# Two VectorE sums moved ahead in the queue of an attention and expert kernel

## The diff under test

In the body of VectorE's queue, x2 moves from behind the wo product to between the zf product and the we product, and the zf sum moves from behind x2 to between the we product and the wo product. No instruction is added or taken away, and no other engine's queue is touched.

```diff
                         tt(zf[:, :], P_Q[:, :], ke_r[:, s, :], ALU.mult).then_inc(q_real, 1)
+                    if back:
+
+                        dve.wait_ge(out_mm, z + 1)
+                        dve.wait_ge(res_in[1 - k], 16 * (m + k))
+                        half = res[:, 1 - k, s * CH:(s + 1) * CH]
+                        tt(half, half, P_OUT[s][:, :], ALU.add).then_inc(x2, 1)
                     if prev:
                         after(dve, ze_lo, v)
                         dve.wait_ge(we_swapped, v + 1)
                         tt(we[:, :], P_WE[:, :], ke_r[:, 1 - s, :], ALU.mult).then_inc(e_real, 1)
+                    if att:
+                        dve.wait_ge(q_real, u + 1)
+                        dve.wait_ge(q_terms, u + 1)
+                        tt(zf[:, :], zf[:, :], qs[:, :], ALU.add).then_inc(zc, 1)
+                    if prev:
                         after(dve, zo_lo, v)
                         dve.wait_ge(wo_swapped, v + 1)
                         dve.wait_ge(ko_out, v + 1)
                         tt(wo[:, :], P_WO[:, :], ko_r[:, :], ALU.mult).then_inc(o_real, 1)
-                    if back:
-
-                        dve.wait_ge(out_mm, z + 1)
-                        dve.wait_ge(res_in[1 - k], 16 * (m + k))
-                        half = res[:, 1 - k, s * CH:(s + 1) * CH]
-                        tt(half, half, P_OUT[s][:, :], ALU.add).then_inc(x2, 1)
-                    if att:
-                        dve.wait_ge(q_real, u + 1)
-                        dve.wait_ge(q_terms, u + 1)
-                        tt(zf[:, :], zf[:, :], qs[:, :], ALU.add).then_inc(zc, 1)
```

More of the change, by code:

```diff
@@ L802, in body @@
                         tt(zf[:, :], P_Q[:, :], ke_r[:, s, :], ALU.mult).then_inc(q_real, 1)
[L803 to L810, removed]
                     if back:
@@ L816, in body @@
                         tt(half, half, P_OUT[s][:, :], ALU.add).then_inc(x2, 1)
+                    if prev:
+                        after(dve, ze_lo, v)
+                        dve.wait_ge(we_swapped, v + 1)
+                        tt(we[:, :], P_WE[:, :], ke_r[:, 1 - s, :], ALU.mult).then_inc(e_real, 1)
                     if att:
@@ L820, in body @@
                         tt(zf[:, :], zf[:, :], qs[:, :], ALU.add).then_inc(zc, 1)
+                    if prev:
+                        after(dve, zo_lo, v)
+                        dve.wait_ge(wo_swapped, v + 1)
+                        dve.wait_ge(ko_out, v + 1)
+                        tt(wo[:, :], P_WO[:, :], ko_r[:, :], ALU.mult).then_inc(o_real, 1)
                     for n in jobs_of(m, i, s, 0):
```

## What the kernel has to compute

```python
qf, kf = fft(q, axis=2), fft(k, axis=2)
corr = ifft(qf * conj(kf), axis=2).real
w, idx = top_k(corr, 9); w = softmax(w)
out = sum_i w[i] * v[min(idx[i] + pos, L - 1)]
...
x = x + attention(layernorm(x), ctx, ctx)
h = einsum('nd,krd->nkr', layernorm(x), A)
x = x + einsum('nkr,kdr->nd', h * G[:, :, None], B) * 2.0
```

## Where the time went without the edit

| what | value |
|---|---|
| median time | 1358.38 us |
| profiled execution, its own time | 1360.85 us |
| its span | 1359.0 us |
| PE busy | 1244.8 us (92%) |
| VectorE (DVE) busy | 1081.3 us (80%) |
| ScalarE (ACT) busy | 982.5 us (72%) |
| GpSimd (POOL) busy | 824.5 us (61%) |
| granted TensorE clock, mean | 0.987 |
| chain that ended last | DVE 45%, PE 23%, issue 18%, ACT 12% |
| VectorE's we product waits for ScalarE's we_s | 118.6 us, 64 times |
| TensorE's transposes of w wait for VectorE's w | 43.8 us, 60 times |

### One profiled run, no edit

One profiled execution on the slowest core, in us unless ns is written; L12 is line 12 of the kernel. 1 busy time (PEld: TensorE's weight loads), 2 busy tenths in 40 slices (PEclk: granted clock), 3 DMA queues, 4 the chain that ended last, 5 costly groups with the idle time before them and its releaser, 6 DMA issues.

```text
span 1359.0 us, 24056 instructions
## 1 busy us (share of the span) xinstructions
PE 1244.8 (92%) x6464; PEld 1031.9 (76%) x6464; DVE 1081.3 (80%) x3492; ACT 982.5 (72%) x1762; POOL 824.5 (61%) x774
## 2 busy tenths in 40 slices
PE   2559999999999999999999999999999999999998
PEld 2337788778778877878877787888778788777886
DVE  6788888888888888888788878878887887888742
ACT  6767777777777777777777777777777877877630
POOL 2656576566557656656765765676576567557620
PEclk9969999999999999999999999999999999999999
DMA  6221111101111110111111011111101111110000
GB/s 201 97 86 55 63 63 40 63 23 62 62 62 62 39 62 23 62 62 62 62 39 62 23 62 62 62 62 39 62 23 62 62 62 60 40 58 28 32 32 31
DMA packets 29438, 77.04 MB, mean 57 GB/s; under 512 B 4320, under 2 KB 4448, under 8 KB 29408
## 3 DMA queue, kind: packets, MB, share of 16 engines
q1 hardware_dynamic: 29408, 76.69, 16.1%
HBM read 59.90 MB, written 16.78 MB: 56 GB/s over the span
## 4 chain that ended last, share of the span: by engine, by line
DVE 45%; PE 23%; issue 18%; ACT 12%; DVEq 1%; DMA 0%; SPq 0%; ACTq 0%; POOL 0%; POOLq 0%
PE bank L348 7%; DVE w L714 6%; PE bank L350 6%; PE bank L349 6%; DVE rest L701 5%; DVE rest L709 5%; DVE top L696 4%; DVE next L705 4%; ACT wo_s L489 3%; ACT qs L489 3%; DVE stats L687 3%; DVE t_lo L795 3%; DVE act_in L726 2%; PE bank L467 2%; DVE w L720 2%
## 5 line engine op out<-in xcount | busy, mean ns | idle before, releaser
L348 PE MATMUL bank<-aw_hi,t_hi 128*128 128x288 f32 (+1 forms) x768 | 252.5, 329 | 1.1 <-DVE t_lo L795 1.1
L350 PE MATMUL bank<-aw_hi,t_lo 128*128 128x288 f32 (+1 forms) x768 | 252.6, 329 | 0.0
L349 PE MATMUL bank<-aw_lo,t_hi 128*128 128x288 f32 (+1 forms) x768 | 252.4, 329 | 0.0
L650 POOL TENSOR_TENSOR qs<-qs,ke_i 128x512 f32<-128x512 f32 x64 | 82.7, 1293 | 276.6 <-ACT ke_i L554 276.6
L348 PE MATMUL bank<-bt_hi,t_hi 128*128 128x512 f32 x512 | 203.1, 397 | 1.7 <-DVE t_lo L795 1.1
L350 PE MATMUL bank<-bt_hi,t_lo 128*128 128x512 f32 x512 | 203.3, 397 | 0.0
L349 PE MATMUL bank<-bt_lo,t_hi 128*128 128x512 f32 x512 | 203.2, 397 | 0.0
L348 PEld LDWEIGHTS bank<-aw_hi,t_hi 128*128 128x128 f32 x768 | 144.7, 188 | 14.2 <-issue 1.3
L349 PEld LDWEIGHTS bank<-aw_lo,t_hi 128*128 128x128 f32 x768 | 144.7, 188 | 12.9
L350 PEld LDWEIGHTS bank<-aw_hi,t_lo 128*128 128x128 f32 x768 | 144.8, 188 | 11.5
L583 ACT ACTIVATE w<-bank,neg_max 128x128 f32<-128x128 f32 x256 | 73.0, 368 | 109.4 <-DVE rest L701 109.4
(11 more groups left out here) (113 smaller groups left out, 3459.9 us busy)
## 6 DMA issues: line engine op xcount, KB each, us to landing
xa<-x SPq DMA_DIRECT2D x32, 512.0 KB, 3.2
c<-ctx SPq DMA_DIRECT2D x64, 256.0 KB, 3.4
res<-x SPq DMA_DIRECT2D x32, 512.0 KB, 3.6
out<-y SPq DMA_DIRECT2D x32, 512.0 KB, 2.9
y<-b_t SPq DMA_DIRECT2D x10, 256.0 KB, 2.6
res<-a_t SPq DMA_DIRECT2D x6, 256.0 KB, 4.1
y<-a_t SPq DMA_DIRECT2D x5, 256.0 KB, 3.4
act_in<-a_t SPq DMA_DIRECT2D x5, 256.0 KB, 4.3
```

Of the source, the lines that this page charges most:

```text
L348: nc.tensor.matmul(dst, st[0], mv_[0], start=start, stop=False)
L349: nc.tensor.matmul(dst, st[0], mv_[1], start=False, stop=False)
L350: return nc.tensor.matmul(dst, st[1], mv_[0], start=False, stop=stop)
L650: tt(qs[:, :], qs[:, :], ke_i[:, s, :], ALU.mult).then_inc(q_terms, 1)
```

## Expected

The prediction took TensorE's own queue to limit the first stage's gain and GpSimd to set the second stage's end: 30 full trips x 0.4 us = 12 us, 1358.4 - 12 = 1346 us, between 1336 and 1355.

## Measured

Change in run time: -1.7%.

The changed kernel took 1335.43 us (median of 4 runs, 1334.09 to 1335.79) against 1358.38 us: 22.95 us less, a ratio of 0.9826 with a 95% interval of 0.9814 to 0.9838.

What follows compares the result with a forecast made beforehand.

Steps and rivals of the forecast that it cites:

- the 0.4 us a trip: Whole loop: TensorE's next work, and ScalarE's and GpSimd's, starts 0.4 us earlier per trip; 30 full trips give 12 us.
- VectorE moves up by 0.60 + 0.75 - 0.23 = 1.1 us: VectorE, behind the moved sums: x2 saves 0.60 us, the zf sum 0.75, less 0.23 by which it overruns its wait.
- The first stage gives back 0.42 us, TensorE's wait for w: First stage, ahead of the transposes of w: TensorE has only 0.42 us of waiting; beyond that its own queue limits.
- The second stage passes on 0.4 us, since GpSimd sets its end: Second stage: GpSimd, full from the qs product on, sets the end, which comes 0.4 us earlier, not 0.7 or 1.1.
- A second wait of TensorE: Expert layer's first matmuls: some 0.35 us more, if returned, makes about 0.75 us a trip, 1336 us.
- The second stage's own order gives nothing: Second stage: the delays wait for TensorE, so moving the two sums gains nothing there.
- The way to slower, VectorE meeting GpSimd more often: Both stages: earlier VectorE and GpSimd instructions lengthen each other by some 0.5 us a trip, 1373 us; slower had chance 0.04.

## Looking back

### Why the prediction was right in its direction and half in its size

The prediction was 1346 us, 12 us faster, by 30 trips of 0.4 us. Measured were 1335.4 us, 23 us faster: the 26 trips of the hardware loop became 0.87 us shorter each, 0.57 us in the first stage and 0.30 in the second. The step that failed is the 0.4 us a trip. It held TensorE's wait for w in the first stage, which was too small, and nothing of the second stage's own; and the way to it, three added numbers for VectorE's lead, left out how VectorE waits for GpSimd.

**The main cause.** The change lets one small VectorE instruction of the first stage, the gate product, be issued before GpSimd begins its wo sum, where it was issued 0.19 us behind that start and waited through the sum. It ends 1.21 us earlier, w comes 0.99 us earlier, and TensorE no longer waits for w at the end of the first stage. Two kernels that shift this meeting show it. With x2 alone moved ahead, the product was still 0.18 us too late and the time stood at 1358.7 us; with a further GpSimd instruction of 0.32 us ahead of its wo sum the product came through, and the time fell to 1337.2 us. In the changed kernel, 0.60 us more of VectorE's work, a second wo product, made the gate product late again by 0.13 us, and the time rose from 1335.4 to 1356.8 us.

**VectorE moves up by 0.60 + 0.75 - 0.23 = 1.1 us: wrong as a sum, about right at the end.** The gates begin only 0.64 us earlier. The prediction put the x2 sum into VectorE's 1.84 us wait ahead of the we product, as the matmuls of x2 are done by then. But in the first stage VectorE waits 1.65 us ahead of x2, by the profile for the residual's load, and in the trip shown the we product begins 6.54 us into the stage where it began at 6.13. The zf sum takes 0.91 us there, not 0.75, and 1.17 in the mean of all trips and stages where it took 0.77. What made the end nearly 1.1 us is the step at the gate product. That the sum does not hold is shown by the halves: x2 alone and the zf sum alone brought 0 and 2 us, not shares of 23.

**The first stage gives back 0.42 us, TensorE's wait for w: mis-sized.** It gave 0.57. The 0.42 us are counted from the end of the last matmul as the profile models it, 0.39 us behind its start; but these matmuls start 0.23 us apart. From the last one's start (719.88 us) to the transposes of w (720.69) are 0.81 us, and 0.81 - 0.23 = 0.58 us is what TensorE could win. It won all of it, since w came 0.99 us earlier.

**The second stage passes on 0.4 us, since GpSimd sets its end: right in the mechanism, wrong in taking its length as fixed.** With GpSimd's last instruction there cut to 64 columns, the changed kernel fell to 1310.4 us and that stage from 19.77 to 18.80, so GpSimd does set the end. But the change shortened the stage by 0.30 us, which the prediction put at nothing. Of VectorE's four masking instructions, with which the stage ends, two came behind the end of GpSimd's last one before, and one after: 0.21 us. The other 0.09 us is that GpSimd's last instruction ends 18.22 us into the stage where it ended at 18.31. It begins its work 0.17 us earlier, as TensorE's transposes of act_in no longer wait for VectorE at the stage's start, and loses 0.08 us of that in the instruction before its last, which takes 1.37 us for 1.29, as a masking instruction came in ahead of it. The kernel with x2 alone moved and the further GpSimd instruction bears this out: there GpSimd's last instruction ended 0.16 us earlier, two masking instructions still followed, and the stage lost 0.15 us. The 0.30 us come with the first stage's order, not the second's own: with the change in the first stage alone the kernel took 1335.7 us, and the second stage 19.78 us.

**A second wait of TensorE, some 0.35 us at the expert layer's first matmuls, which if returned would make 0.75 us a trip and 1336 us: near in time, not in mechanism.** These matmuls did begin 4.28 us into the second stage where they began at 4.72. But the stage ends with GpSimd, and part of it was lost again: TensorE's wait for w at the stage's end grew from 1.00 to 1.15 us. That 1336 us lies so close to the measured time is luck.

**The second stage's own order gives nothing: right.** With the sums moved in the first stage alone the kernel had the whole gain, 1335.7 us.

**The way to slower, VectorE meeting GpSimd more often: the meeting was right, its sign was not.** The prediction priced it at 0.5 us a trip, 1373 us. The zf sums took 25.6 us more over the run (0.77 to 1.17 us each) and the masking 16.0 us more, the gate product 16.7 and another small instruction behind it, neg_max, 11.1 us less; GpSimd's wo_s takes 1.74 us where its we sum did before. But GpSimd has 4.0 us of waiting behind the first stage's work, so its delay costs nothing there, and VectorE's gate product now comes through a whole instruction of GpSimd's earlier.

The Trainium skill has a rule that bears on this step ("SBUF — State Buffer", section "Who interferes with whom"): a VectorE instruction with two inputs in SBUF contends with a GpSimd instruction that reads SBUF, and whichever is issued second waits until the first has ended. The trace agrees: after the change the we product, with one input in PSUM, took 0.69 us within GpSimd's we_s product, while the gate product, with both in SBUF, took 0.23 us in the last trip, where GpSimd was idle, and 1.17 us when issued behind the start of GpSimd's wo sum. That a shared port is the reason is the page's word; the runs show the waiting and what ends it.

### What to carry to other kernels

Where VectorE and GpSimd run side by side on SBUF, an instruction that takes 0.2 us in one place and 1.2 in another may be waiting for GpSimd without a semaphore, as here; look up which GpSimd instruction ends just ahead of its end. The gain of moving work on VectorE then comes in steps of a GpSimd instruction: here each half of the change gave 0 and 2 of 23 us, and a delay of 0.3 us on GpSimd's side gave 21.5. Before a wait of TensorE is taken as what there is to win, measure it from the pace of the matmuls' starts and not from their modelled ends.

### What the hardware showed that was not expected

GpSimd's queue did not keep VectorE out: between two GpSimd instructions that follow each other at once, one waiting VectorE instruction got in. In VectorE's masking of w it was one at each passage and not two: its four equal instructions, issued back to back, took 0.29, 1.38, 1.37 and 0.28 us, and each long one ended about 0.15 us behind a GpSimd instruction's end. GpSimd paid when the instruction let in was long: the one behind the zf sum (128 x 512) took 1.72 to 1.79 us in place of 1.29 in every kernel here, and it was the wo_s product or the we sum according to where the zf sum came through.
